# Expert weights for overflow tiles: from SyncE's direct loads to GpSimd's indirect gathers

## What was changed

The 15 loads of `w_over` leave SyncE's queue and become indirect DMAs that GpSimd issues. Each takes the row number of every partition from column j of `over_w`, in place of one register value read from its first partition. Five are issued ahead of the first store of the loop, and one more behind the stores of tiles 1, 3, 5, ..., 19. The waits on `route_place`, on `ffn_out` and on the load of j - 3 move with them.

```diff
@@ experts_gpsimd @@
                 for g in range(NT):
                     send(sorted_d, by(placei[:, c, g:g + 1]), rows_of[c][:, g, :], None).then_inc(sem("sent"), 16)
+            pool.wait_ge(sem("route_place"), 3)
+            pool.wait_ge(sem("ffn_out"), moe.count("out", 4))
+
+            def fetch(j):
+                if j >= 3:
+                    pool.wait_ge(sem(f"w_over{j % 3}"), 16 * (j // 3))
+                send(w_over[j], None, wE_d, by(over_w[:, j:j + 1])).then_inc(sem(f"w_over{j % 3}"), 16)
+
+            for j in range(5):
+                fetch(j)
             for t in range(N_TILE):
                 pool.wait_ge(sem("tile_y"), t + 1)
                 send(chosen_d, by(tile_x(t)[:, D + 1:ROW]), y_tile[:, t % 8, :], None, bounds_check=2 * T - 1, oob_is_err=False)\
                     .then_inc(sem(f"y_sent{t // 4 % 2}"), 16)
+                if t % 2 == 1 and t // 2 + 5 < NOVER:
+                    fetch(t // 2 + 5)
@@ block.sync @@
-            sp.wait_ge(sem("route_place"), 3)
-            sp.wait_ge(sem("ffn_out"), moe.count("out", 4))
-            for j in range(NOVER):
-                if j >= 3:
-                    sp.wait_ge(sem(f"w_over{j % 3}"), 16 * (j // 3))
-                row = nc.sync.value_load(over_w[0:1, j:j + 1], min_val=0, max_val=NE * P)
-                sp.dma_start(w_over[j], wE_d[bass.ds(row, P), :]).then_inc(sem(f"w_over{j % 3}"), 16)
```

## The computation

```python
logits = xt @ Wr.T + bias                       # xt [1024, 256], 16 experts
probs = jax.nn.softmax(logits, axis=-1)
topk_val, topk_idx = jax.lax.top_k(probs, 2)
w = topk_val / (jnp.sum(topk_val, axis=-1, keepdims=True) + EPS)
g = jnp.einsum('th,ehi->tei', xt, Wg)           # Wg, Wu [16, 256, 128]
u = jnp.einsum('th,ehi->tei', xt, Wu)
y = jnp.einsum('tei,eih->teh', jax.nn.silu(g) * u, Wd)   # Wd [16, 128, 256]
routed = jnp.einsum('tke,tk,teh->th', oh, w, y)
shared = jax.nn.silu(xt @ sWg) * (xt @ sWu) @ sWd
```

## Where the time went without the edit

| | |
|---|---|
| time before, median of 3 | 643.89 us (640.64 to 646.28) |
| the profiled execution's own time | 644.74 us |
| its span in the profile | 642.9 us |
| TensorE busy | 508.5 us (79%) |
| VectorE busy | 372.3 us (58%) |
| GpSimd busy | 267.9 us (42%) |
| mean granted TensorE clock | 0.865 |

### Profiler output for the unedited kernel

One profiled execution on the slowest core, in us unless ns is written; L12 is line 12 of the kernel. 1 busy time (PEld: TensorE's weight loads), 2 busy tenths in 40 slices (PEclk: granted clock), 3 DMA queues, 4 the chain that ended last, 5 costly groups with the idle time before them and its releaser, 6 DMA issues.

```text
span 642.9 us, 10575 instructions
## 1 busy us (share of the span) xinstructions
PE 508.5 (79%) x4069; PEld 371.1 (58%) x4069; DVE 372.3 (58%) x784; ACT 234.9 (37%) x510; POOL 267.9 (42%) x248
## 2 busy tenths in 40 slices
PE   2976899999998999997885239748989896079875
PEld 1545558886885877665523114636667575068865
DVE  2756568884986887556457124975557564223321
ACT  6135863342432333345710000544356441024430
POOL 4034535553522233345467720278661102715560
PEclk9978699999998999997786558957799877569997
DMA  4990071000000000100049718411010000298316
GB/s 155 403 390 5 3 218 39 1 1 1 0 1 0 2 0 1 48 5 2 2 120 240 187 42 322 168 33 27 15 26 1 3 1 25 107 313 278 107 60 197
DMA packets 26337, 57.00 MB, mean 89 GB/s; under 512 B 4829, under 2 KB 17298, under 8 KB 25392
## 3 DMA queue, kind: packets, MB, share of 16 engines
q1 hardware_dynamic: 19936, 45.06, 20.7%
q0 software_dynamic: 6352, 11.26, 6.3%
HBM read 45.28 MB, written 12.37 MB: 90 GB/s over the span
## 4 chain that ended last, share of the span: by engine, by line
PE 28%; issue 12%; DVE 5%; another core or an unknown queue 3%; ACT 2%; POOL 1%; DMA 1%; DVEq 0%; SPq 0%; POOLq 0%; ACTq 0%
PE ps L1322 5%; PE ps L1708 4%; PE ps L1319 2%; PE ps L1332 1%; PE ps L1716 1%; PE ps L1734 1%; PE ps L403 1%; DVE work L1270 1%; PE ps L1127 1%; PE ps L1381 1%; PE ps L1093 1%; POOL chosen L1793 1%; PE ps L691 1%; PE ps L1357 1%
## 5 line engine op out<-in xcount | busy, mean ns | idle before, releaser
L691 PE MATMUL ps<-x_split,gate_up_split 128*128 128x512 f32 x408 | 103.6, 397 | 0.0
L691 PEld LDWEIGHTS ps<-x_split,gate_up_split 128*128 128x128 f32 x408 | 77.5, 190 | 19.0 <-issue 2.1
L884 POOL TENSOR_TENSOR gate_up_split<-wbig,gate_up_split 128x768 fp32r<-128x768 f32 (+1 forms) x25 | 44.3, 1773 | 67.6 <-ACT gate_up_split L824 67.2
L1920 POOL DMA_INDIRECT work<-new_kv,prepi x40 | 43.6, 1089 | 51.5 <-DMA new_kv<-work 40.3
L890 POOL TENSOR_TENSOR down_split<-wbig,down_split 128x384 fp32r<-128x384 f32 (+1 forms) x25 | 29.4, 1175 | 58.1 <-ACT down_split L831 58.1
L715 PE MATMUL ps<-hidden_split,down_split 128*128 128x512 f32 x168 | 45.9, 403 | 8.4 <-ACT hidden_split L873 6.9
L873 ACT ACTIVATE hidden_split<-work 128x512 fp32r<-128x512 f32 x34 | 21.4, 630 | 72.5 <-DVE work L801 72.5
L1920 POOL DMA_INDIRECT work<-in_cache_dram,prepi x40 | 38.0, 949 | 20.1 <-issue 11.9
L1793 POOL DMA_INDIRECT chosen<-work x31 | 30.6, 987 | 33.7 <-ACT work L1779 18.9
L806 DVE TENSOR_TENSOR hidden_split<-work,hidden_split 128x512 fp32r<-128x512 f32 x34 | 29.9, 881 | 23.1 <-ACT hidden_split L873 23.1
L715 PEld LDWEIGHTS ps<-hidden_split,down_split 128*128 128x128 f32 x168 | 31.9, 192 | 17.3 <-issue 10.5
(11 more groups left out here) (309 smaller groups left out, 1164.1 us busy)
## 6 DMA issues: line engine op xcount, KB each, us to landing
wbig<-in_wE_dram SPq DMA_DIRECT2D x1, 6528.0 KB, 19.1
wbig<-in_wF_dram SPq DMA_DIRECT2D x1, 4992.0 KB, 21.3
wbig<-work SPq DMA_DIRECT2D x32, 128.0 KB
sorted<-wmid SPq DMA_DIRECT2D x1, 3999.0 KB, 15.2
wbig<-in_wG_dram SPq DMA_DIRECT2D x1, 3072.0 KB, 28.1
work<-in_wE_dram SPq DMA_DIRECT2D x6, 384.0 KB
work<-chosen SPq DMA_DIRECT2D x8, 256.0 KB, 4.8
work<-sorted SPq DMA_DIRECT2D x1, 1935.0 KB
```

What stands on the lines that cost most here:

```text
L691: mm = nc.tensor.matmul(o, gus[:, w % 2, a, 2 * m + k, :], xs[:, b, k, n * HALF:(n + 1) * HALF], start=(k == 0 and a == b), stop=(k == KC ...
L884: nc.gpsimd.tensor_tensor(gus[:, k % 2, 1, 0:self.gu_chunks], self.gate_up[:, :, j * P:(j + 1) * P], gus[:, k % 2, 0, 0:self.gu_chunks].bi ...
L1920: return nc.gpsimd.indirect_dma_start(dst, None, table, bass.IndirectOffsetOnAxis(ap=rows.bitcast(U32), axis=0), **({} if bound is None el ...
```

## A guess before measuring

The prediction took the kernel, where the change acts, to be bound by TensorE and its feeding. It summed 643.9 us, 1.1 us for a later last store and 1 us at the front to 646.0 us, range 640.0 to 656.0.

## On the chip

New time over old: 1.0253, so slower.

| | before | after |
|---|---|---|
| median of 10 runs | 644.53 us (640.64 to 651.4) | 660.97 us (656.54 to 666.5) |
| ratio, with its 95% interval | 1 | 1.0253 (1.0212 to 1.0293) |
| the profiled execution's own time | 644.74 us | 660.47 us |
| its span | 642.9 us | 658.2 us |
| mean granted TensorE clock | 0.865 | 0.855 |

What follows compares the result with a forecast made beforehand.

Steps and rivals of the forecast that it cites:

- TensorE paces the loop: Expert loop: bound by TensorE and its feeding, one tile in about 1.54 us, with GpSimd idle after each store.
- SyncE's loads cost nothing: SyncE's queue: TensorE waits for none of the weight loads, so removing them from SyncE gains nothing directly.
- a gather costs GpSimd 1.29 us: GpSimd: each gather counted like a store, 0.99 us plus 0.30 us of issue.
- The way to a slower kernel that the prediction named: GpSimd: if a 3 KB-row transfer costs 1 us more, ten add 10 us, 656 us; slower by over 1%: 0.30.
- the loop should not feel the lag of GpSimd: Expert loop: last store 1.1 us later, but tile 19's store still lands before tile 24's scaling on ScalarE.
- The sum: Whole kernel: 643.9 us plus 1.1 us for the last store and 1 us at the front, 646.0 us.
- the mean tile for roughly 1.6 us: Expert loop: average time per tile up to the last store at 624.86, of which a store takes GpSimd 1.29 us.
- The part on GpSimd's time alone: GpSimd from tile 1: 29 stores and 10 gathers, 39 x 1.29 = 50.3 us, last store 1.1 us later.
- this store in time for tile 24: Tile 19's store starts at 610.5, lands about 2 us later, ahead of tile 24's scaling at 613.63.
- the front costs 1 us: Before TensorE's first transpose: first gathers share DMA engines with the read of sorted rows, estimated 1 us of delay.
- The range: Whole kernel: 640.0 to 656.0 us; faster by over 1% 0.08, within 1% 0.62, slower by over 1% 0.30.

## Looking back

### Why the prediction was wrong

The prediction said 646.0 us, in 640 to 656; measured were 660.97 us, 2.5% slower (ratio 1.0253, 1.0212 to 1.0293).

**The main cause.** Ten more indirect transfers that GpSimd issues while TensorE works through the expert tiles hold up TensorE's results. With all weights loaded by SyncE as before, and ten gathers of only 16 KB into unread columns added on GpSimd, the kernel was slower by 2.2% (1.0191 to 1.0255), with gathers of 16 rows by 2.7% (1.024 to 1.0289). Ten fills of 1.4 us on GpSimd in their place cost 0.6% (1.004 to 1.0087). From the first to the last of the 31 tiles it took 50.7 us before, 62.6 us after, 64.5 us with small gathers and 51.8 us with fills, each in one execution.

**That TensorE paces the loop and that SyncE's loads cost nothing: right.** Pacing SyncE's loads so that they land during the loop gave 642.01 us against 642.74 (0.9958 to 1.0012). In that run the 31 tiles took 48.0 us, 1.7 us over the 46.4 us of an undisturbed loop (30 x 1.545). So what SyncE gave up cost 1.7 us of the loop at most, and the change had next to nothing to win.

**That a gather costs GpSimd 1.29 us: right.** It took 0.99 us and 0.30 us of issue, although its rows are 3 KB. The way to a slower kernel that the prediction named, dearer gathers and 656 us, was near in time but is not what happened.

**That the loop should not feel the lag of GpSimd: the step that failed.** The sum treated GpSimd as an engine that only takes time: 39 starts at 1.29 us, the last store 1.1 us later, ScalarE's scalings in time. What the transfers do to TensorE stood in it at nothing. Measured, the last store started 61.4 us after that of tile 1 and not 50.3 us, and GpSimd waited for tiles in between. The loop took 12.0 us more: 2.0 us are a wait for sorted rows (next point), 3.2 us two stretches at the lower of the two clocks (PEclk 0.69 and 0.66 in windows of 5 us that were at 1.00 before), and the remaining 6.8 us are put down to late results of TensorE. The profile before had a trace of it: GpSimd issued stores alone, and yet 30 tiles took 50.7 us instead of 46.4 us. The prediction took the mean tile for roughly 1.6 us, where its own rows give 1.69, and did not ask what the 4.3 us were.

The part on GpSimd's time alone came out near in size, but not in its reasoning. With ten fills in the gathers' place the loop was 1.1 us longer, yet ScalarE did wait for stores, 2.8 us for that of tile 19. The prediction had called this store in time for tile 24 because it took tile 24 where it ran before, in a loop already 3.7 us behind; with fills the loop was not behind. TensorE, which works up to two tiles ahead, made up part of the waits.

**That the front costs 1 us: too small.** The first tile came 1.0 us later, as estimated, but TensorE then waited 2.0 us more at tile 4 for the second part of the sorted rows. The first gathers had been issued from 563.36 us on, while those rows were being read; that they took DMA time from them is argued, not measured. The first five gathers alone cost 0.5% (1.003 to 1.0065), 3 us.

**The range** was drawn around the cost of GpSimd's time and held no room for a coupling between engines; its upper end, 656, was 646 and ten gathers at 1 us more each.

What stays open is how the transfers reach TensorE, and whether each counts or only dense rows of them. With 31 transfers in the loop it took 2 to 6 us over the undisturbed 46.4 (48.0, 50.7 and 52.0 us, and 51.8 with fills, waits for stores included), with 41 it took 16 to 19 us over, lower clock and other waits included. That isn't proportional. While fills kept the stores to two every 3.8 us, the loop fell behind by 0.4 us in 23 tiles, against 3.7 us before. That points to how densely they follow one another, in one execution; kept 1.41 us apart instead, the stores held TensorE up as before (0.9977 to 1.0052).

### What to carry to other kernels

A transfer that needs no gather is best left where a direct load can issue it: with SyncE's 15 loads, paced through the loop, the loop was within 1.7 us of undisturbed. The Trainium skill, "DMA: Bandwidth & Descriptors", section "SWDGE vs HWDGE vs iDMA", gives the same division, plain transfers to SyncE or ScalarE and irregular ones to GpSimd; these runs agree, with 0.9985 against 1.032 for the ten loads of the loop. Before indirect transfers are put beside a dense stretch of small matmuls, replace them on GpSimd by fills of the same length and by gathers of a few bytes: the two runs part GpSimd's time from what the issue does to others. And where a pipelined loop takes longer per tile than its undisturbed tiles, find out what holds up the others before adding more of any kind of work to it.

### What the runs showed of the hardware

TensorE's signals can come late while the records show its matmuls through. In the trace's record of semaphore updates before the change, the signal of tile 10's gate and up stands at 588.03 us and that of tile 11 at 588.21, 0.18 us apart, though the eight matmuls of one take 0.89 us on the chain; so tile 11's matmuls were under way, and tile 10's through, before tile 10's signal came. Set against the modelled ends of their matmuls, 19 of 77 recorded signals of TensorE in the loop were over 0.3 us late before and 32 of 77 after, by up to 2.3 and 4.1 us; of ScalarE's and VectorE's, none was late by more than 0.01 us in either. With small gathers it was 34 of 81, with fills 9 of 79. The late ones often come in bunches, those of three or four groups of matmuls within 0.2 us. The Trainium skill, "SBUF — State Buffer", section "SBUF: two separate sides", says that of the engines' ports only the pair shared by VectorE and GpSimd causes contention. That fits the fills, which write 128x1536 elements for 1.4 us and leave TensorE alone, and ScalarE and VectorE, whose instructions keep their lengths (0.28 and 0.29 us in the loop). No run here shows by which way the late signals come.

The issue of an indirect transfer on GpSimd hardly depends on its size: 0.87 us of busy time for 16 rows of 128 bytes, 0.98 us for 128 rows of 128 bytes, 0.95 to 0.99 us for 128 rows of 3 KB, each with about 0.3 us of issue.
